# The flag of an eight-core graph layer made before its tail, with the rows of x loaded once and the tail's small work moved between engines

### What is the reference?

```python
def reference(x, adj, L0_gnn_a):          # x 4096x64 f32, adj 4096x4096 int32, a 128x1
    src, dst = x @ a[:64, 0], x @ a[64:, 0]
    e = src[:, None] + dst[None, :]
    e = jnp.where(e > 0, e, 0.01 * e)
    e = jnp.where(adj > 0, e, -9e15)
    y = x + jax.nn.softmax(e, axis=1) @ x
    m, v = jnp.mean(y, -1, keepdims=True), jnp.var(y, -1, keepdims=True)
    return (y - m) / jnp.sqrt(v + 1e-5)
```

### What does the change do?

- The check sum runs on TensorE after block 29 instead of after block 31, and VectorE makes the flag before the tail's first step. SyncE reads the flag before it waits for the results and branches on it after the store; the other three engines read it where they did, after their last work.
- The row sum's exponential and its ratio move to the head of ScalarE's order, and the load of the Sqrt table from behind chunk 8 to behind the third quarter's high parts. `s_top` is computed straight from the PSUM.
- The columns of each core are permuted on the host so that its own rows are the first 4 blocks of x. The two loads `own` and `own_t` go; TensorE transposes four blocks, and ScalarE copies them.
- In the tail the four eps terms are ScalarE squares instead of GpSimd products, and the fourth addition goes from VectorE to GpSimd.

```diff
-ACT_ORDER = [("edges", 3), ("high", (0, 0)), ("high", (0, 1)), ("edges", 4), ("s", 0), ("high", (1, 0)), ("high", (1, 1)),
-             ("edges", 5), ("high", (2, 0)), ("high", (2, 1)), ("edges", 6), ("edges", 7), ("high", (3, 0)), ("high", (3, 1)),
-             ("edges", 8), ("ratio", 0), ("edges", 9), ("edges", 10), ("edges", 11)]
+ACT_ORDER = [("ratio", 0), ("edges", 2), ("high", (0, 0)), ("high", (0, 1)), ("edges", 3), ("s", 0), ("edges", 4),
+             ("high", (1, 0)), ("high", (1, 1)), ("edges", 5), ("high", (2, 0)), ("high", (2, 1)), ("root", 0), ("edges", 6),
+             ("high", (3, 0)), ("high", (3, 1)), ("edges", 7), ("edges", 8), ("edges", 9), ("edges", 10), ("edges", 11)]
 G_ORDER = [("scale", (0, 0)), ("scale", (0, 1)), ("low", (0, 0)), ("low", (0, 1)), ("scale", (1, 0)), ("scale", (1, 1)),
            ("scale", (2, 0)), ("scale", (2, 1)), ("low", (1, 0)), ("low", (1, 1)), ("scale", (3, 0)), ("scale", (3, 1)),
            ("low", (2, 0)), ("low", (2, 1)), ("low", (3, 0)), ("low", (3, 1))]
 MEAN_AT = 12
-
-
-AT = {0: "top turned", 1: "top spread", 14: "s copied"}
+CHECKS_AT = 29
+
+
+AT = {0: "top spread"}
 DVE_ORDER = []
 for _b in range(FIRST[-1]):
     DVE_ORDER.append(("code", _b))
...
 GROUPS = [(0, 2), (2, 3), (3, 4)]
 RES_BY_ACT = GROUPS[0][1]
-ADD_BY_GPSIMD = [0, 1, 2]
+ADD_BY_GPSIMD = [0, 1, 2, 3]
 ROW_ORDER = [
-    ("sum", 0), ("sum", 1), ("z", 0), ("sum", 2),
-    ("stat", 0), ("z", 1), ("aggr", 0), ("sum", 3), ("stat", 1), ("z", 2), ("add", 3), ("aggr", 1),
-    ("stat", 2), ("z", 3), ("aggr", 2), ("stat", 3), ("rstd", 0), ("aggr", 3), ("shift", 0),
+    ("sum", 0), ("sum", 1), ("z", 0), ("sum", 2), ("stat", 0), ("z", 1), ("sum", 3), ("aggr", 0), ("stat", 1),
+    ("z", 2), ("aggr", 1), ("stat", 2), ("z", 3), ("aggr", 2), ("stat", 3), ("rstd", 0), ("aggr", 3), ("shift", 0),
     ("rstd", 1), ("res", 2), ("rstd", 2), ("res", 3)]
 ROW_STEP = {step: n + 1 for n, step in enumerate(x for x in ROW_ORDER if x[0] not in ("sum", "add", "res"))}
-def gat_layernorm(nc, x_all, adj_t, x_own, x_own_t, a, adj_rows, out):
+def gat_layernorm(nc, x_all, adj_t, a, adj_rows, out):
     NB, D = x_all.shape[0] * x_all.shape[2], x_all.shape[3]
     N = P * NB
     HALF = N // 2
-    R = x_own_t.shape[1]
+    R = adj_rows.shape[0]
     T = R // P
     W = D + 1
     BANK = 512
...
         acc = pb("acc", [P, T, BANK], F32)
         early = pb("early", [P, 4, BANK], F32)
         p_srep = early[:, 0, :]
-        p_s = early[:, 1, P:P + T]
+        p_own_t = early[0:D, 3, :]
+        p_s = early[:, 3, 0:T]
         p_stats = early[0:2, 1, 0:P]
         p_top = early[:, 2, 0:4]
         p_a1 = early[0:D, 2, P:2 * P]
...
             for c in range(len(CHUNKS)):
                 sp.dma_start(adj[:, chunk_blocks(c), :], adj_t[FIRST[c] * P * R:FIRST[c + 1] * P * R]
                              .rearrange("(p b i) -> p b i", p=P, i=R)).then_inc(adj_loaded[c], 16)
-            sp.dma_start(own[:, :, :], x_own).then_inc(own_loaded, 16)
-
+
+            sp.wait_ge(flag_ready, 1)
+            is_general = sp.value_load(flag[0:1, 0:1], min_val=0, max_val=1)
             sp.wait_ge(res_by_act, RES_BY_ACT)
             sp.wait_ge(res_by_dve, T - RES_BY_ACT)
             sp.dma_start(out, res[:, :, :]).then_inc(res_stored, 16)
             sp.wait_ge(res_stored, 16)
-            with general(sp):
+            with sp.If(is_general > 0):
                 for t in range(T):
                     if t >= 1:
...
             nc.tensor.matmul(p_a1, a_row[:, 0:D], ones[0:1, :], start=True, stop=True).then_inc(a_spread, 1)
             nc.tensor.matmul(p_a2_dve, ones[0:1, :], a_row[:, D:2 * D], start=True, stop=True).then_inc(a_spread, 1)
-            pe.wait_ge(own_t_loaded, 16)
+            pe.wait_ge(x_loaded[0], 16)
+            for t in range(T):
+                last = nc.tensor.transpose(p_own_t[:, t * P:(t + 1) * P], xs[:, t, :], ident[:, :])
+            last.then_inc(own_turned, 1)
+            pe.wait_ge(own_t_ready, 1)
             pe.wait_ge(a_ready, 1)
             nc.tensor.matmul(p_srep, a1_rep[:, :], own_t[:, :], start=True, stop=True).then_inc(srep_summed, 1)
...
             nc.tensor.transpose(p_stats, stats[:, :], ident[:, :]).then_inc(stats_turned, 1)
             pe.wait_ge(turns_ready, 5)
             nc.tensor.matmul(p_top, ones[0:1, :], log_row[:, :], start=True, stop=False, skip_group_check=True)
-            pe.wait_ge(top_step, 2)
-            nc.tensor.matmul(p_top, ones[0:2, :], top_row[:, :], start=False, stop=True, skip_group_check=True)\
-                .then_inc(top_spread, 1)
             for t in range(T):
                 last = nc.tensor.matmul(p_s[:, t:t + 1], own_t[:, t * P:(t + 1) * P], a1_rep[:, 0:1],
                                         start=True, stop=True)
             last.then_inc(s_summed, 1)
+            pe.wait_ge(top_step, 2)
+            nc.tensor.matmul(p_top, ones[0:2, :], top_row[:, :], start=False, stop=True, skip_group_check=True)\
+                .then_inc(top_spread, 1)
             def products(b, t):
                 rows = slice(t * P, (t + 1) * P)
...
                     last = products(b, t)
                     if b == NB - 1:
                         last.then_inc(products_done, 1)
+                if b == CHECKS_AT:
+                    pe.wait_ge(checked, 4)
+                    nc.tensor.matmul(p_checks, ones[:, 0:1], checks[:, :], start=True, stop=True).then_inc(checks_summed, 1)
                 if b == MEAN_AT:
                     pe.wait_ge(mean_ready, 3)
                     for t in range(T):
                         nc.tensor.matmul(acc[:, t, 2 * W:3 * W], tiny[:, :], mean_rows[:, :],
                                          start=False, stop=False, skip_group_check=True)
-            pe.wait_ge(checked, 4)
-            nc.tensor.matmul(p_checks, ones[:, 0:1], checks[:, :], start=True, stop=True).then_inc(checks_summed, 1)
-
             with general(pe):
                 nc.tensor.matmul(early[0:D, 0, 0:P], a_row[:, D:2 * D], ones[0:1, :], start=True, stop=True).then_inc(gen_a, 1)
                 pe.wait_ge(gen_ready, 1)
...
         @block.scalar
         def _(act):
             act.dma_start(a_row[:, :], a.rearrange("n o -> o n")).then_inc(a_loaded, 16)
-            act.dma_start(own_t[:, :], x_own_t).then_inc(own_t_loaded, 16)
             def edges(c):
...
                                      xs[:, h * (NB // 2):(h + 1) * (NB // 2), :].rearrange("p b d -> p (b d)"),
                                      ACT.Square, accum_out=sums_sq[:, h:h + 1]).then_inc(squares_ready, 1)
+            act.wait_ge(own_turned, 1)
+            nc.scalar.copy(own_t[:, :], p_own_t).then_inc(own_t_ready, 1)
             squares(0)
             squares(1)
             edges(0)
             edges(1)
-            edges(2)
             act.wait_ge(top_ready, 1)
             for w, scale in enumerate((-1.0, -SLOPE)):
                 nc.scalar.activation(g32[:, w, :, D], nd[:, :], ACT.Exp, bias=bias[:, w:w + 1], scale=scale)\
...
                 nc.scalar.activation(f[:, :], s_top[:, :], ACT.Exp, scale=1.0 - SLOPE).then_inc(f_ready, 1)
                 act.wait_ge(f_ready, 1)
                 nc.scalar.mul(ratio[:, :], f[:, :], BELOW_BYTE / ABOVE_BYTE).then_inc(ratio_ready, 1)
+
+            def root_table(_):
+
                 act.wait_ge(table_loaded, 1)
                 nc.scalar.activation(std[:, 0:1], eps[:, :], ACT.Sqrt).then_inc(table_loaded, 1)
...
                 act.wait_ge(s_summed, 1)
                 nc.scalar.copy(sc[:, :], p_s).then_inc(sc_ready, 1)
-            steps = {"s": own_s, "edges": edges, "high": lambda n: high_part(*n), "ratio": ratio_of_sums}
+            steps = {"s": own_s, "root": root_table, "edges": edges, "high": lambda n: high_part(*n), "ratio": ratio_of_sums}
             for what, n in ACT_ORDER:
                 steps[what](n)
             for t in range(T):
                 act.wait_ge(products_done, t + 1)
                 nc.scalar.copy(below[:, t, :], acc[:, t, 2 * W:4 * W]).then_inc(below_ready, 1)
+            for t in range(T):
+                act.wait_ge(added[t], 1)
+                nc.scalar.activation(eps_den[:, t:t + 1], total[:, t, D:W], ACT.Square, scale=float(np.sqrt(EPS)))\
+                    .then_inc(eps_ready, 1)
             act.wait_ge(table_loaded, 2)
             for k, (first, end) in enumerate(GROUPS):
                 for t in range(first, end):
...
                     elif n == stop:
                         return
-            dve.wait_ge(srep_summed, 1)
-            until("top turned")
             dve.wait_ge(stats_turned, 1)
             nc.vector.tensor_reduce(top_col[:, :], p_stats, AX_X, ALU.max).then_inc(top_step, 1)
             dve.wait_ge(top_step, 1)
             dve.wait_ge(turns_ready, 5)
-            nc.vector.tensor_scalar(top_row[:, :], turns[:, :], top_col[:, :], None, ALU.mult).then_inc(top_step, 1)
+            dve.wait_ge(consts_ready, 2)
```

(47 more changed lines are left out.)

### What did one profiled run look like?

One profiled execution on the slowest core, in us unless ns is written; L12 is line 12 of the kernel. 1 busy time (PEld: TensorE's weight loads), 2 busy tenths in 40 slices (PEclk: granted clock), 3 DMA queues, 4 the chain that ended last, 5 costly groups with the idle time before them and its releaser, 6 DMA issues.

```text
span 50.5 us, 833 instructions; the slowest of 8 cores (48.6 to 50.5 us)
## 1 busy us (share of the span) xinstructions
PE 25.6 (51%) x285; PEld 21.5 (43%) x285; DVE 32.9 (65%) x71; ACT 28.9 (57%) x44; POOL 34.3 (68%) x52
## 2 busy tenths in 40 slices
PE   0081000894494002999949999992698970000000
PEld 0050000303493003999939999991466740000000
DVE  0000499957999850497799998932999948993000
ACT  0580536262895919979994399089997050382000
POOL 3999999999979799999999993984000007810000
PEclk9999999999999999999999999999999999955555
DMA  0399999899999999999999989941000000000300
GB/s 0 56 292 247 203 255 309 299 315 335 292 257 318 344 344 312 325 383 370 318 338 273 351 289 307 357 182 47 0 0 0 0 0 0 6 6 15 102 0 0
DMA packets 2391, 9.90 MB, mean 196 GB/s; under 512 B 273, under 2 KB 530, under 8 KB 1746
## 3 DMA queue, kind: packets, MB, share of 16 engines
q1 hardware_dynamic: 2304, 9.70, 60.8%
q10 hardware_dynamic: 82, 0.13, 1.4%
HBM read 9.70 MB, written 0.13 MB: 195 GB/s over the span
## 4 chain that ended last, share of the span: by engine, by line
DMA 50%; SPq 13%; DVE 8%; ACT 7%; issue 5%; PE 4%; POOL 2%; ACTq 0%; DVEq 0%
DMA adj<-adj_t 50%; SPq L271 11%; ACT word L385 6%; PE acc L319 3%; SPq L269 2%; DVE adj L463 2%; PE acc L322 1%; DVE res L549 1%; POOL total L256 1%; DVE mean_var L535 1%; DVE z L526 1%; DVE z_stats L531 1%; DVE both L516 1%; POOL eps_den L688 1%; ACT below L434 1%
## 5 line engine op out<-in xcount | busy, mean ns | idle before, releaser
L463 DVE SCALAR_TENSOR_TENSOR adj<-early,nd,word 128x512 f32<-128x512 f32 x32 | 22.0, 743 | 6.2 <-ACT word L385 6.0
L319 PE MATMUL acc<-g,adj 128*128 128x130 f16 x128 | 17.6, 234 | 6.5 <-POOL g L632 4.8
L385 ACT ACTIVATE word<-adj 128x1024 uint8<-128x1024 int32 (+2 forms) x12 | 15.9, 1340 | 7.0 <-DMA adj<-adj_t 7.0
L322 PE MATMUL acc<-g,adj 128*128 128x130 f16 x128 | 17.5, 233 | 0.0
L319 PEld LDWEIGHTS acc<-g,adj 128*128 128x128 fp8e4 x128 | 13.3, 105 | 8.1 <-issue 4.2
L322 PEld LDWEIGHTS acc<-g,adj 128*128 128x128 fp8e4 x128 | 13.5, 105 | 0.0
L632 POOL TENSOR_TENSOR g<-g 128x520 f16<-128x520 f32 x8 | 9.0, 1144 | 1.1 <-ACT g L390 1.1
L663 POOL TENSOR_TENSOR g<-xs,g 128x512 f32<-128x512 f32 x8 | 8.3, 1062 | 0.1
L251 POOL MEMSET word<- 128x2048 f32 x4 | 7.0, 1794 | 0.0
L475 DVE TENSOR_TENSOR x_a<-xs,acc 128x512 f32<-128x512 f32 x4 | 2.6, 682 | 5.7 <-DMA xs<-x_all 5.7
L256 POOL TENSOR_TENSOR total<-both 128x65 f32<-128x65 f32 x3 | 0.9, 295 | 6.9 <-DVE both L516 6.9
(11 more groups left out here) (62 smaller groups left out, 27.3 us busy)
## 6 DMA issues: line engine op xcount, KB each, us to landing
adj<-adj_t SPq DMA_DIRECT2D x5, 1024.0 KB, 19.5
adj<-adj_t SPq DMA_DIRECT2D x5, 512.0 KB, 10.8
xs<-x_all SPq DMA_DIRECT2D x2, 512.0 KB, 5.8
adj<-adj_t SPq DMA_DIRECT2D x2, 256.0 KB, 25.3
own_t<-x_own_t ACTq DMA_DIRECT2D x1, 128.0 KB, 7.7
own<-x_own SPq DMA_DIRECT2D x1, 128.0 KB, 24.8
out<-res SPq DMA_DIRECT2D x1, 128.0 KB, 1.7
a_row<-a ACTq DMA_DIRECT2D x1, 0.5 KB
```

What stands on the lines that cost most here:

```text
L319: nc.tensor.matmul(acc[:, t, 0:2 * W], lanes[:, b, ABOVE_LANE, rows], g[:, 0, b, :, :].rearrange("p h w -> p (h w)"), start=(b == 0), stop ...
L322: return nc.tensor.matmul(acc[:, t, 2 * W:4 * W], lanes[:, b, BELOW_LANE, rows], g[:, 1, b, :, :].rearrange("p h w -> p (h w)"), start=Fal ...
L385: nc.scalar.activation(edge[:, chunk_blocks(c), :], adj[:, chunk_blocks(c), :], ACT.Sign)\
L463: nc.vector.scalar_tensor_tensor(out=code[:, b, :], in0=p_srep, scalar=nd[:, b:b + 1], in1=word[:, b, :], op0=ALU.is_gt, op1=ALU.add).then ...
```

### How long did it take before?

| | |
|---|---|
| time, median of 3 | 53.59 us |
| profiled execution: time, span of the slowest core (6) | 53.24 us, 50.5 us |
| spans of the 8 cores | 48.6 to 50.5 us |
| busy: PE, DVE, ACT, POOL | 25.6, 32.9, 28.9, 34.3 us |
| HBM read | 9.70 MB; 292 to 383 GB/s in most slices of the loading |
| last eight code steps (L463) | from 34.98, 5.52 us in all |
| last products end, copies of them begin | 40.88 us |
| additions `total` on GpSimd (L256) | start 41.69, 42.40, 43.11; the fourth, on DVE, 43.64 |
| last rows of res end on DVE and ACT; store issued | 45.63, 45.71; 45.74 us |
| flag made (L560) | 45.73 to 45.87 us |
| own_t (ACT queue), own (SP queue) | 128 KB each, 7.7 and 24.8 us from issue to landing |
| mean granted TensorE clock, core 6 | 0.938; 0.50 from 46 us on |

### What did the forecast say?

The prediction took the late flag with PE's branch at the exit, and the adjacency stream, to bound the kernel. Its terms 2.4 + 0.4 + 0.3 = 3.1 us off 53.59 gave 50.5 us, range 49.9 to 51.4.

### What happened to the run time?

The kernel now needs 4.3% less time.

The changed kernel takes 50.41 us (median of 10 runs, 50.17 to 50.69); the kernel before took 53.5 us in the median of its 10 (52.45 to 54.42). The ratio is 0.9574, with a 95% interval of 0.9505 to 0.9643; it is taken from undisturbed runs alone, which for the kernel before are its two fastest (52.45 and 52.93), so it shows less than the two medians do (0.942).

A forecast was written before the change was run, and what follows sets the result against it.

The forecast's parts named there:

- the exit: Kernel's end: with the flag made before the tail, PE's 1.7 us excess and SP's late flag read go, 2.4 us together.
- the front: Adjacency stream up to the last products: 128 KB fewer ahead of the chunks, 0.4 us; table load 0.1; 0.4 kept.
- the tail: After the products: an addition leaves DVE (0.2 us), GpSimd's additions run uninterrupted, std(0) waits until near 43.6; net 0.3 us.
- The step that missed: At the closing barrier: SP, with the store behind it, ends last, its 48.5 becoming 47.8, PE's 1.7 us excess gone.
- little slack: ScalarE's new order puts the table load and last casts ahead of chunk 7; of the front's gains only 0.4 was kept.
- Two readings of the forecast: At the exit, every engine reads the flag; in the stream, eight code steps at 0.66 us follow chunk 8.
- The strongest way to a slower kernel: Two 1.28 us table loads in the tail for Square, code steps starved by 1 us: 54.1 us; chance of slower 0.02.

### Why was the prediction right?

The forecast was 50.5 us, by three terms: 2.4 us from the exit, 0.4 from the front, 0.3 from the tail. The time is 50.41 us. The cause of the first term is shown, but its size was too large by 0.75 us; the front's 0.4 can only be estimated; the tail gave nothing; and 0.7 us came from outside the cores' spans, where the forecast had nothing. That the sum came out within 0.1 us is luck.

**The main cause is the flag's place.** Before, the flag was made last, and TensorE's branch around the unused program took 3.3 to 3.9 us on every core, so that it reached the closing barrier 1.7 to 2.2 us behind SyncE and its landed store. With the flag made ahead of the tail, the branch of 3.6 to 4.1 us ends beside the tail's work. With the flag alone put back and the rest kept, the kernel took 54.87 us, 4.5 us more, and more than the kernel before. The early flag alone, added to the kernel before, brought 53.68 down to 52.16 us and the mean core's span from 49.8 to 47.8 us, which the whole change leaves at 47.7. The other 1.75 us, from 52.16 to 50.41, come only when the rest is added to the early flag: 1.2 of them in the slowest core's span, 0.5 outside the spans.

The Trainium skill, in "Runtime: NRT & Kernel Launch" under "Instruction fetch mechanics", says that a taken branch to a target outside the fetched window waits for a DMA of the target's page, in blocks of 16 KiB. The traces agree: a packet of 16 KB goes with this branch while it runs, and a second one after it.

**The exit: 2.4 us forecast, 1.65 us measured.** From the store's issue to the barrier it took 4.9 us in the mean of the cores before and 3.25 us after. The step that missed is that the store keeps its 1.7 us to landing: it landed after 2.4 to 3.3 us. PE's early branch does this. With TensorE's branch left out it landed after 1.7 to 1.8 us on all cores, 2.1 us passed from issue to barrier, and the kernel took 49.11 us. With the branches of ScalarE and VectorE held back until it had landed, it still took up to 3.1 us; with the early flag in the kernel before, which still makes both of the dropped loads, up to 3.1 us too. What follows this branch is its second fetch of 16 KB. It starts 0.7 to 1.2 us after the branch has ended, which is beside the store, and takes 0.9 to 1.3 us. The last eight of the store's 128 rows, by their number one DMA engine's share, start within 0.1 us of its end on all eight cores. On core 3 the fetch runs from 45.88 to 47.18 us, all other rows have been started by 46.43, and the last eight start at 47.17. Before, the branch came so late that the store's rows were written ahead of both fetches. About 1.3 us of the gain are given back here.

**Outside the spans: nothing forecast, 0.7 us measured.** The time outside the slowest core's span fell from 2.8 to 2.1 us; with the flag put back behind the tail it was 4.6 us. In both kernels with the late branch its second fetch starts behind the span's end, 0.3 to 0.9 us after it, and in the changed kernel it lies inside. That fits the 0.7 us, but it doesn't show them. Why it is 2.8 us in one kernel with a late branch and 4.6 in another stays open.

**The front: 0.4 us forecast, some 0.4 estimated, and not shown to come from the loads.** The front is all up to the last products. In the one traced execution of each kernel there is no gain in it: the copies of the products start at 39.72 us before and 39.75 after, in the mean of the cores. But over all runs the mean core's span fell by 2.1 us, about 0.5 more than the exit explains. And three traced variants of the changed kernel that share its front (one with the flag put back, one with the branches of ScalarE and VectorE held back, one without TensorE's branch) start the copies at 39.41 to 39.54 us in the mean of the cores, while the early flag added to the kernel before has 40.13. The estimate of 0.4 is taken from these differences. The reason that the forecast gave for its term, the 128 KB fewer ahead of the chunks, isn't borne out: with two unused loads in the places of the dropped ones the copies start at 39.50 and the time is 50.47 us. That run was on another chip, and a floor hides small gains in it, so the loads aren't ruled out either. What did bring the 0.4 stays open between the loads, the new orders and the shorter `s_top`.

The same front gave away 1.0 us. No core starts the copies before 39.24 us, and four of eight start by 39.27. That is a floor of ScalarE's order: the load of the Sqrt table, 1.28 us, and its 0.20 us activation now stand ahead of the bytes for block 16, VectorE waits 1.65 us for these on every core, and its 16 steps of 0.68 us then run to the end. With the load moved behind ScalarE's last bytes all cores start the copies by 38.55 us, and the kernel takes 49.37 us. The prediction saw "little slack" in that order and gave it no price; it was 1.0 us.

**The slowest core: nothing forecast.** The early flag alone leaves the slowest core's span at 49.6 us with a mean core of 47.8; the whole change has 48.4 and 47.7, so 1.2 us less in the slowest core. Against the kernel before it is less: there the slowest core stood 0.9 us above the mean one in the four fastest runs (50.7 and 49.8), here 0.7. The operation `s_top`, on four numbers for each partition, is one part. It read SBUF beside a busy GpSimd and took 0.55 to 0.80 us on the cores before, 0.37 to 0.80 on seven cores with the early flag alone, and 4.01 us on the eighth, the slowest. In the whole change it reads PSUM and takes 0.22 us on all eight. How often the long stall comes in runs without a trace isn't known, so its share of the 1.2 us stays open.

**The tail: 0.3 us forecast, none measured** (4.86 and 4.91 us from the copies to the store's issue). Up to the last statistics VectorE is 0.17 us ahead of before, measured from the start of the copies. But ScalarE now makes all four eps terms before the first deviation, which therefore starts 3.11 us after the copies instead of 2.31, and VectorE waits 0.17 us for it. The forecast named this delay, but put the deviation at 43.6 us, which is 2.7 us after the copies, and took it to be off the path.

Together the exit's 1.65 us, the front's estimated 0.4, the slowest core's 0.2 and the 0.7 outside the spans make 3.0 of the 3.1 us. Two readings of the forecast were loose and moved no term: GpSimd doesn't read the flag, and a code step takes 0.68 to 0.69 us, not 0.66.

The strongest way to a slower kernel had two parts. Two more table loads in the tail, because Square would need another table, did not come: the eps squares take 0.20 us each with no load beside them. A delay of the code steps by another 1 us did come, not by the transposes or the early ratio but by the table load's new place.

### What carries over to other kernels?

When a kernel ends with a branch around a program that is hardly ever needed, look at the branch instructions of every engine: here one of them ended the kernel, though no busy time showed it. Decide early and branch where the engine has slack, and then look at whether the transfers that follow the branch still land as fast: here the fetch of instructions after it made the store land 0.7 to 1.6 us late. When a table load is moved, its new place has to be read for slack too, and an engine that waits 4 us for another is the place for it.

### What did the runs show that was not expected?

- TensorE's taken branch costs 3.3 to 4.3 us; ScalarE's, SyncE's and VectorE's cost 0.05 to 0.07 us. A fetch of 16 KB of instructions starts 0.7 to 1.2 us after its end in the changed kernel, and a store of 128 KB beside it lands up to 1.6 us late, up to 2.1 us with two unused loads put in.
- A VectorE operation of 128x4 from SBUF took 0.37 to 4.01 us beside GpSimd, and 0.22 us with the same operator and a PSUM source. That was at an earlier place in the kernel, where GpSimd was busy too: on core 3 it made three additions from 11.86 to 14.46 us, and `s_top` started at 13.55. The Trainium skill, in "SBUF — State Buffer" under "SBUF: two separate sides", describes a port pair that VectorE's faster modes and GpSimd lock for a whole instruction, with the loser blocked; the long case, which ended with the fourth GpSimd operation in a row and not the first, agrees with the blocking and shows that the wait can outlast one instruction.
- The time outside the slowest core's span isn't a constant of the chip: 2.1 us in the changed kernel, 2.8 in the one before, 4.6 with the flag put back.
